# Attention and a mixture of experts on one core: fewer transfers, a column of sums instead of a wide one, and V weighted in one visit

### Which function is being tuned?

```python
# x: 8 x 512 x 128, 16 heads of 8, 8 experts of capacity 512, top 2
xn = layernorm(x)
q, k, v = xn @ Wq, xn @ Wk, xn @ Wv            # per head; rope on q and k
scores = q @ k.T / sqrt(8), causal
attn = softmax(scores) @ v @ Wo
h = relu(disp @ ew1 + eb1); eo = h @ ew2 + eb2  # rows dispatched by the router's top 2
y = eo[ids, pos] * (probs * keep), summed over the 2
out = x + attn + y
```

### What was edited?

Queries reach memory in one transfer a batch and come back in one broadcast transfer a quad. Keys are stored with parts inside, and each of three loads fills 24 adjacent partitions. The negated maxima are made on VectorE before the transpose, in two halves of a 32-column tile; one bf16 matmul turns both, ScalarE copies them, and one transfer takes both rows to Q. A quad's output goes in one transfer to memory. From there the row sums come back as 128 x 64, are inverted, are stored, and come back broadcast. The last batch's outputs don't go that way: TensorE turns them, VectorE scales them by the row, and TensorE turns them back. V is weighted in one visit, at unit 6, and not in two at units 4 and 8.

```diff
-    q_dram = nc.dram_tensor("q_dram", (B, DK, PARTS, HEADS, S), BF16, kind="Internal").ap()
-    k_dram = nc.dram_tensor("k_dram", (B, PARTS, DK, HEADS, S), BF16, kind="Internal").ap()
+    q_dram = nc.dram_tensor("q_dram", (B, PARTS, DK, HEADS, S), BF16, kind="Internal").ap()
+    k_dram = nc.dram_tensor("k_dram", (B, DK, PARTS, HEADS, S), BF16, kind="Internal").ap()
+    o_dram = nc.dram_tensor("o_dram", (B, HEADS, VW, S), F32, kind="Internal").ap()
+    r_dram = nc.dram_tensor("r_dram", (B, HEADS, S), F32, kind="Internal").ap()
...
-        negm = sb("negm", [16, 2, 2, P], BF16)
+        negs = sb("negs", [P, 2, 2, 16], BF16)
+        negm = sb("negm", [32, 2, P], BF16)
...
-        oT = sb("oT", [P, 2, S])
-        den = sb("den", [P, 2, S])
+        oT = sb("oT", [P, S])
+        dcomp = sb("dcomp", [P, 64])
+        rcomp = sb("rcomp", [P, 64])
+        rbc = sb("rbc", [P, S])
...
+                if w == 0:
+                    sp.dma_start(q_dram[b].rearrange("i d h n -> (d h) i n"), parts[:, 0]).then_inc(s["qk_stored"], 16)
+                else:
+                    for k in range(PARTS):
+                        sp.dma_start(k_dram[b, :, k], parts[:, 1, k, :]).then_inc(s["qk_stored"], 16)
+            def load_slot(b, j):
+                sp.wait_ge(s["qk_stored"], 64 * b + 64)
+                q = q_dram[b].rearrange("i d h n -> (i d) h n")[:, 4 * j:4 * j + 4, :]
+                q = q.rearrange("r (o h) n -> r o (h n)", o=1).broadcast_to([PARTS * DK, PARTS, 4 * S])
+                sp.dma_start(Q[0:MROW, j].rearrange("p h n -> p (h n)"), q).then_inc(slot_loaded[j], 16)
                 for i in range(PARTS):
-                    dst = q_dram[b, :, i] if w == 0 else k_dram[b, i]
-                    sp.dma_start(dst, parts[:, w, i, :]).then_inc(s["qk_stored"], 16)
-            def load_slot(b, j):
-                sp.wait_ge(s["qk_stored"], 96 * b + 96)
-                for k in range(PARTS):
-                    src = q_dram[b].rearrange("d i h n -> (d i) h n")[:, 4 * j:4 * j + 4, :]
-                    sp.dma_start(Q[k * PARTS * DK:(k + 1) * PARTS * DK, j], src).then_inc(slot_loaded[j], 16)
-                for i in range(PARTS):
-                    src = k_dram[b].rearrange("k d h n -> (k d) h n")[:, 4 * j:4 * j + 4, :]
-                    sp.dma_start(K[i:MROW:PARTS, j], src).then_inc(slot_loaded[j], 16)
+                    k = k_dram[b].rearrange("d k h n -> (d k) h n")[:, 4 * j:4 * j + 4, :]
+                    sp.dma_start(K[i * PARTS * DK:(i + 1) * PARTS * DK, j], k).then_inc(slot_loaded[j], 16)
             def next_slot(b, j):
@@ -252,21 +261,34 @@
                 g = QUADS * b + j
                 sp.wait_ge(s["negm_ready"], g + 1)
-                for k in range(2):
-                    sp.dma_start(Q[MROW + k:MROW + k + 1, j].rearrange("p h (t q) -> p (h t) q", q=P),
-                                 negm[:, j % 2, k, :]).then_inc(m_loaded[j], 16)
+                sp.dma_start(Q[MROW:MROW + 2, j].rearrange("k h (t q) -> k (h t) q", q=P),
+                             negm[:, j % 2, :]).then_inc(m_loaded[j], 16)
             def store_o(b, j):
                 g = QUADS * b + j
                 sp.wait_ge(s["o_copied"], g + 1)
-                at_least(sp, s["out_ready"], b - 1)
-                for dst, r in ((oT, 0), (den, DK)):
-                    for h in range(4):
-                        row = (4 * j + h) * DK
-                        sp.dma_start(dst[row:row + DK, b % 2, :],
-                                     osb[VW * h + r:VW * h + r + DK, j % 2, :]).then_inc(o_stored[j % 2], 16)
+                sp.dma_start(o_dram[b, 4 * j:4 * j + 4].rearrange("h r n -> (h r) n"), osb[:, j % 2, :]).then_inc(o_stored[j % 2], 16)
+            def load_o(b):
+                for p in range(2):
+                    sp.wait_ge(o_stored[p], 16 * (2 * b + 2))
+                at_least(sp, s["rec_ready"], b)
+                sp.dma_start(dcomp[:], o_dram[b, :, DK].rearrange("h (a n) -> h a n", n=64)).then_inc(s["d_loaded"], 16)
+                at_least(sp, s["out_ready"], b)
+                sp.dma_start(oT[:], o_dram[b, :, 0:DK, :]).then_inc(s["o_loaded"], 16)
+            def store_recip(b):
+                sp.wait_ge(s["rec_ready"], b + 1)
+                sp.dma_start(r_dram[b].rearrange("h (a n) -> (h a) n", n=64), rcomp[:]).then_inc(s["rec_stored"], 16)
+            def load_recip(b):
+                sp.wait_ge(s["rec_stored"], 16 * b + 16)
+                at_least(sp, s["on_ready"], b)
+                src = r_dram[b].rearrange("h (o n) -> h o n", o=1).broadcast_to([HEADS, DK, S])
+                sp.dma_start(rbc[:], src).then_inc(s["rbc_loaded"], 16)
...
+                if b > 0:
+                    load_o(b - 1)
...
+                if not last:
+                    store_o(b, 0)
+                if b > 0:
+                    store_recip(b - 1)
                 if last:
+                    load_recip(b - 1)
                     sp.wait_ge(s["eo_added"], 16 * TS * E)
                     sp.wait_ge(s["part3"], 2 * B)
                     for i in range(4):
                         load_ffn(i)
                 else:
                     next_slot(b, 1)
-                store_o(b, 0)
+                    if b > 0:
+                        load_recip(b - 1)
+                load_max(b, 3)
                 if prep is not None:
                     store_parts(prep, 1)
-                load_max(b, 3)
+                if not last:
+                    store_o(b, 1)
                 if last:
                     for i in range(4, B):
                         load_ffn(i)
                 else:
                     next_slot(b, 2)
-                store_o(b, 1)
-                if not last:
                     load_max(b + 1, 0)
...
-            def neg_rest(b, j):
+            def negate(b, j):
                 g = QUADS * b + j
+                dve.wait_ge(s["rowmax_done"], NA * (g + 1))
+                at_least(dve, s["mt_ready"], g - 1)
+                v.tensor_scalar(negs[:, j % 2, 0, :], rmax[:, j % 2, :], -1.0, None, ALU.mult).then_inc(s["neg_first"], 1)
                 dve.wait_ge(s["neg_first"], g + 1)
-                v.scalar_tensor_tensor(out=negm[:, j % 2, 1, :], in0=bank_misc[0:16, 0:P], scalar=-1.0, in1=negm[:, j % 2, 0, :],
-                                       op0=ALU.mult, op1=ALU.subtract).then_inc(s["negm_ready"], 1)
+                v.scalar_tensor_tensor(out=negs[:, j % 2, 1, :], in0=rmax[:, j % 2, :], scalar=-1.0, in1=negs[:, j % 2, 0, :],
+                                       op0=ALU.mult, op1=ALU.subtract).then_inc(s["neg_rest"], 1)
             def finish_recip(b):
-                for p in range(2):
-                    dve.wait_ge(o_stored[p], 256 * (b + 1))
-                v.reciprocal(den[:, b % 2, :], den[:, b % 2, :]).then_inc(s["rec_ready"], 1)
+                dve.wait_ge(s["d_loaded"], 16 * b + 16)
+                at_least(dve, s["rec_stored"], 16 * b)
+                v.reciprocal(rcomp[:], dcomp[:]).then_inc(s["rec_ready"], 1)
             def finish_norm(b):
-                dve.wait_ge(s["rec_ready"], b + 1)
-                v.tensor_tensor(oT[:, b % 2, :], oT[:, b % 2, :], den[:, b % 2, :], ALU.mult).then_inc(s["on_ready"], 1)
+                dve.wait_ge(s["o_loaded"], 16 * b + 16)
+                dve.wait_ge(s["rbc_loaded"], 16 * b + 16)
+                v.tensor_tensor(oT[:], oT[:], rbc[:], ALU.mult).then_inc(s["on_ready"], 1)
...
+            def scale_o(j):
+                turned = bank_a[j % 3][:].rearrange("p (t h r) -> p t h r", t=TS, h=4)
+                rec = o_rec[:].rearrange("p (t h r) -> p t h r", t=TS, h=4)
+                dve.wait_ge(s["o_turned"], j + 1)
+                at_least(dve, s["o_scaled"], j)
+                v.reciprocal(rec, turned[:, :, :, DK:DK + 1]).then_inc(s["o_recip"], 1)
+                dve.wait_ge(s["o_recip"], j + 1)
+                if j == 0:
+                    dve.wait_ge(s["eo_added"], 16 * TS * E)
+                v.tensor_tensor(otok[:].rearrange("p (t h d) -> p t h d", t=TS, h=HEADS)[:, :, 4 * j:4 * j + 4, :],
+                                turned[:, :, :, 0:DK], rec.broadcast_to([P, TS, 4, DK]), ALU.mult).then_inc(s["o_scaled"], 1)
...
-                        if a == 3 and j < 3:
-                            neg_rest(b, j + 1)
-                        elif a == 3 and not last:
-                            neg_rest(b + 1, 0)
+                        if a == NA - 1 and j < 2:
+                            negate(b, j + 2)
+                        elif a == NA - 1 and not last:
+                            negate(b + 1, j - 2)
...
+                            if j > 1 and a == 3:
+                                scale_o(j - 2)
...
-                            if (j, a) == (1, 7):
+                            if (j, a) == (1, 9):
                                 finish_recip(b - 1)
-                            if (j, a) == (1, 9):
+                            if (j, a) == ((2, 1) if last else (2, 9)):
```

(97 more changed lines are left out.)

### Where does the old version spend its time?

The page is one execution under the profiler, slowest core; times in us unless marked ns, Lnnn a source line. Parts: engine busy times, 40 slices in busy tenths (PEclk is TensorE's granted clock), DMA queues, the critical chain, the costliest instruction groups (busy, mean ns, idle before and its releaser), DMA issues.

```text
span 585.2 us, 9862 instructions
## 1 busy us (share of the span) xinstructions
PE 484.4 (83%) x3365; PEld 259.2 (44%) x3365; DVE 380.3 (65%) x812; ACT 276.5 (47%) x518; POOL 263.5 (45%) x471
## 2 busy tenths in 40 slices
PE   4859979879987896798989888998899789977851
PEld 1324444444543443354456446554356446633311
DVE  4958858985776578556775767575856575548403
ACT  2434631544572555444645465554545463546520
POOL 4511200348795888663226731564236521664410
PEclk9979985967995898769799898998999898989775
DMA  5595300123223322424334424334343541333351
GB/s 148 141 270 153 102 1 2 42 62 110 54 54 76 100 78 61 114 58 128 85 83 90 98 80 131 89 70 104 96 95 72 129 123 26 69 70 85 83 137 29
DMA packets 61624, 52.65 MB, mean 90 GB/s; under 512 B 11584, under 2 KB 53236, under 8 KB 61576
## 3 DMA queue, kind: packets, MB, share of 16 engines
q1 hardware_dynamic: 53760, 48.29, 30.5%
q0 software_dynamic: 6656, 3.38, 4.5%
q10 hardware_dynamic: 1160, 0.37, 0.3%
HBM read 31.26 MB, written 19.33 MB: 86 GB/s over the span
## 4 chain that ended last, share of the span: by engine, by line
PE 46%; DVE 17%; SPq 15%; issue 8%; POOL 5%; DMA 4%; ACT 3%; POOLq 0%; DVEq 0%; ACTq 0%
PE bank L986 10%; SPq L268 7%; PE bank L974 7%; PE bank L953 6%; PE bank L1021 5%; DVE rmax L478 5%; DVE den L493 4%; PE bank L909 4%; POOL ffn_rows L714 3%; PE bank L934 3%; SPq L244 3%; PE bank L1014 3%; PE bank L955 3%; DMA Q<-negm 2%; SPq L241 1%
## 5 line engine op out<-in xcount | busy, mean ns | idle before, releaser
L478 DVE TENSOR_REDUCE rmax<-bank 128x1 f32<-128x384 f32 (+3 forms) x352 | 214.3, 636 | 135.1 <-PE bank L955 129.8
L830 ACT ACTIVATE probs<-bank 128x512 f32<-128x512 f32 x320 | 185.9, 598 | 215.0 <-PE bank L974 212.1
L726 POOL TENSOR_SCALAR_AFFINE_SELECT probs<-probs 128x256 f32<-128x256 f32 (+1 forms) x320 | 125.6, 472 | 223.7 <-ACT probs L830 221.6
L953 PE MATMUL bank<-K,Q 72*128 72x512 bf16 (+3 forms) x512 | 148.5, 331 | 11.0 <-DVE rmax L478 10.8
L974 PE MATMUL bank<-Q,K 74*128 74x512 bf16 (+3 forms) x512 | 132.6, 323 | 19.1 <-DMA Q<-negm 15.8
L986 PE MATMUL bank<-probs,vaug 128*32 128x512 f32 (+3 forms) x1024 | 98.2, 508 | 11.9 <-POOL probs L726 11.9
L955 PE MATMUL bank<-maskb,identb 128*128 128x128 bf16 x512 | 107.6, 237 | 0.0
L974 PEld LDWEIGHTS bank<-Q,K 74*128 74x128 bf16 x512 | 44.9, 103 | 93.5 <-issue 67.7
L698 POOL DMA_INDIRECT slot_rows<-xrow,slot x64 | 64.1, 1002 | 14.9 <-issue 14.9
L953 PEld LDWEIGHTS bank<-K,Q 72*128 72x128 bf16 x512 | 54.0, 106 | 35.9 <-DVE rmax L478 21.1
L955 PEld LDWEIGHTS bank<-maskb,identb 128*128 128x128 bf16 x512 | 55.1, 108 | 17.5 <-issue 4.8
(11 more groups left out here) (110 smaller groups left out, 417.1 us busy)
## 6 DMA issues: line engine op xcount, KB each, us to landing
Q<-q_dram SPq DMA_DIRECT2D x96, 96.0 KB
K<-k_dram SPq DMA_DIRECT2D x96, 96.0 KB
q_dram<-parts SPq DMA_DIRECT2D x24, 128.0 KB
k_dram<-parts SPq DMA_DIRECT2D x24, 128.0 KB
ffn_rows<-probs SPq DMA_DIRECT2D x9, 256.0 KB, 4.4
slot_rows<-probs SPq DMA_DIRECT2D x8, 264.0 KB, 6.5
dsp<-slot_rows SPq DMA_DIRECT2D x8, 264.0 KB, 2.9
res<-in_L_attn_x_dram SPq DMA_DIRECT2D x8, 256.0 KB, 2.9
```

What stands on the lines that cost most here:

```text
L478: v.tensor_reduce(rmax[:, j % 2, :].rearrange("p (h t) -> p h t", t=TS)[:, heads[0]:heads[-1] + 1, qt], bank_a[n % 3][:, 0:len(heads) * ke ...
L726: p.affine_select(out=tile, in_=tile, compare_op=ALU.is_ge, fill=0.0, base=0, pattern=pattern, channel_multiplier=-1).then_inc(s["probs_ma ...
L830: a.activation(probs[:, j % 2, u * 512:(u + 1) * 512], bank_b[u % 2][:], ACT.Exp, scale=SCALE).then_inc(s["exp_done"], 1)
L953: t.matmul(bank[:, i * keys:(i + 1) * keys], Q[0:MROW, j, h, qt * P:(qt + 1) * P], K[0:MROW, j, h, 0:keys], start=True, stop=False)
```

### How long did it take before?

| what | before |
|---|---|
| median of 3 runs | 587.58 us |
| the profiled execution's own time | 587.22 us |
| its span | 585.2 us |
| TensorE busy | 484.4 us (83%) |
| VectorE busy | 380.3 us (65%) |
| ScalarE busy | 276.5 us (47%) |
| GpSimd busy | 263.5 us (45%) |
| mean granted TensorE clock | 0.88 |
| chain that ended last: TensorE, VectorE, SyncE's queue, DMA | 46%, 17%, 15%, 4% |
| output issues (`oT` and `den` from `osb`) | 256, 16 KB each |

### What happened to the run time?

New time over old: 0.9042, so faster.

| | before | after |
|---|---|---|
| median of 4 runs | 586.47 us | 531.66 us |
| ratio, with its 95% interval | | 0.9042 (0.8958 to 0.9125) |
| span of the profiled execution | 585.2 us | 528.7 us |
| TensorE busy, and not busy, in it | 484.4, 100.8 us | 462.8, 65.9 us |
| mean granted TensorE clock | 0.88 | 0.927 |

What follows compares the result with a forecast made beforehand. It took the kernel as bound in turn by TensorE, nearly full in the four bodies with experts, and elsewhere by SyncE's queue and VectorE. Terms of 6, 11, 4 and 9 us made 30 of 587.6 us: 558 us, range 543 to 573.

Steps and rivals of the forecast that it cites:

- The queue: SyncE's queue: seven of eight output issues a quad go, saving 11 of 15.8 us max-row waits and 4 of 5.8 us denominator waits.
- The reciprocal: VectorE's wide reciprocal, 3.35 us in seven bodies, 23 us, becomes one of 64 columns; partly hidden by TensorE's work, so 9 us.
- The end: From last weighting to output projection: 14.1 us become about 8 us with evict, turn, scale, turn back and copy; 6 us go.
- The sum: Whole kernel: the end 6, max-row waits 11, earlier denominator waits 4 and reciprocal 9 make 30 us, of 587.6.
- One visit moves nothing by itself: Weighting V in one visit of about 2.4 us for two: no gain; score pipelines two or three banks deep pause slightly longer.
- The way to a slower end: Round trips ahead of max rows in the in-order queue, some 2 us a body, ScalarE starved: about 595 us; slower, chance 0.03.

### Why was the prediction right in direction and short in size?

The forecast was 558 us with a range of 543 to 573; 531.66 us were measured. The main cause of the gain is that TensorE no longer stood behind three late releasers: output issues in SyncE's queue, the wide reciprocal on VectorE, and GpSimd's masks of the probabilities. As these waits went, its clock rose and its own work took less time too. The parts were priced in kernels whose output is wrong. With the output in two transfers a quad alone, the kernel before took 559.59 us (27 us less). With the reciprocal on 64 columns alone it took 569.84 us (16 us less). Both took 539.62 us, and with the weighting of V moved to unit 6 besides, 528.16 us, which is the changed kernel's time within the intervals.

**The queue, right as a mechanism and short in size.** The prediction said that eight output issues of 0.66 us each hold back the denominators and the max rows, and counted 15 us for it in the bodies (11 and 4). TensorE's waits for max rows fell from 15.8 to 1.6 us. With two output transfers a quad alone the gain was 27 us: TensorE's idle time fell by 19.2 us (100.8 to 81.6), 6.6 of them at the end, and its busy time by 6.8 us (484.4 to 477.6). The last output landed 1.96 us behind its issue. The Trainium skill, "DMA: Bandwidth & Descriptors", section "Anatomy of one DMA", gives a fixed part of about 2 us, mostly until completion, for transfers that GpSimd issues; these are SyncE's, and 1.96 us is the figure measured for them. What the queue paid is the issue time before that, and it goes far more by the transfer than by the byte: 8 issues of 16 KB took 5.3 us, one of 256 KB takes 0.35 us.

**The reciprocal, right.** The prediction counted 9 us for it in the bodies; the 2.8 us of the end's reciprocal (3.35 less 0.55) make it some 12 us. With the reciprocal alone shortened, TensorE's idle time fell by 13.5 us (100.8 to 87.3), and with its busy time the gain was 16 us.

**The end, mis-sized.** The prediction put the way from last weighting to projection at 8 us, 6 us less than before. It took 3.4 us, 10.7 less: VectorE inverts 16 columns in 0.27 us and scales 128 columns in 0.30 us. Most of this is not the way over TensorE: with only the output in two transfers and the reciprocal short, the same wait was 5.9 us. And TensorE, which before ran the projection behind it in 2.06 us, runs it in 1.14 us.

**The sum, the step that failed first.** It added waits alone: 6, 11, 4 and 9 us, 30 in all, and took TensorE's busy time for a constant. For the waits this was nearly right: over the whole change TensorE's idle time fell by 34.9 us. But its busy time fell too, by 21.6 us, and that is most of what the forecast lacks. With the output in two transfers and the reciprocal short the same shows on an equal number of matmuls, 3365: idle time fell by 27.5 us (100.8 to 73.3) and busy time by 18.4 us (484.4 to 466.0). The mean granted clock rose there from 0.88 to 0.923, and busy time times clock stays within 1%, 426 and 430 us, so the same work ran at a higher clock. The granted clock before had warned of it: 0.82 to 0.84 in the second and third body, which have no experts and where TensorE stood idle for 7.9 and 9.8 us, and 0.95 in a body with experts. Nor were those bodies as full as the prediction had them: the four became 28.4 us shorter, half of the gain. What a pair of waits does shows in windows of the kernel before (length, busy us of the engines with their instructions, granted clock, DMA share, GB/s):

```profile
228.20:230.00 1.80, 0.06 (x2) 0.00 (x0) 1.04 (x1) 0.90 (x2) 1.61 (x3) 1.00 0.09 19
230.00:237.00 7.00, 3.41 (x14) 1.68 (x15) 6.69 (x9) 1.74 (x4) 4.82 (x8) 0.52 0.18 47
```

TensorE waited at 228.2 us for a max row and soon after for a maximum behind the reciprocal, and the clock granted in the 7 us from 230 was 0.52. The Trainium skill, "TensorE: Matmul & The Clock Gate", section "The HAM clock gate", says that the lower clock is the default and that activity releases it. The trace agrees: 1.00 in the changed bodies with experts, where TensorE is busy 54.5 of 56.0 us.

**"One visit moves nothing by itself", wrong.** This term the prediction put at nothing. The changed kernel with V weighted at units 4 and 8 again took 545.03 us, 13 us more than at unit 6. The prediction looked at how long a visit starves ScalarE. It did not ask what the visit waits for. In quad 0 of bodies 4 to 7 GpSimd has scatters of 1.56 us each to issue before it masks the previous quad's last probabilities and augments V, and TensorE came too early at unit 4: 19.5 us of waits, 13.7 of them in four that each end right behind those scatters, against 6.1 us in all with one visit. With two visits at units 6 and 8 the kernel took 523.67 us, so the later hour of the first visit is the cause and not the single visit. The list of waits before the change had the row already, 11.9 us in 5 waits for the masked probabilities. The size of this wait before the change understates it: in the kernel before with output transfers and reciprocal changed it was 18.4 us. The likely reason, which no run isolates, is that faster quads bring TensorE to the masks sooner.

**The way to a slower end, which didn't come.** 595 us would have needed each body to wait for a round trip. TensorE waited once, for 3.0 us in the last body, where the load of experts' rows stood between the broadcast of the reciprocals and the product. That body became only 1.0 us shorter (47.3 to 46.3 us).

### What carries over to other kernels?

Add up the waits that go, and then ask for TensorE's clock in the same stretch: where it lies under its upper level, a wait that goes gives back more than its own length, here about 60% on top (21.6 us of busy time beside 34.9 us of idle time). Price transfers of a queue that stands on the path by their number and shape, not their bytes, and look at what is queued behind them. When a use is moved later, ask what its inputs were waiting for, since two units of slack for an in-order engine with a long scatter in its way were worth 13 us. And a wait on a second releaser can grow once the first one is gone, here from 11.9 to 18.4 us.

### What did the runs show of the hardware?

- Reciprocal on VectorE in float32 took 3.35 us for 512 and 0.548 us for 64 columns, so about 6.3 ns a column ((3350 less 548) over 448), where a product of two 512-column tiles took 0.68 us in all.
- The time of one issue on SyncE hung on the shape of the transfer and hardly on its bytes: 0.62 us for 8 partitions and 16 KB within SBUF, the core's own memory, 0.35 us for 128 partitions and 256 KB from SBUF to the chip's memory, and three loads of the same keys 2.32 us onto every third partition and 1.35 us onto adjacent ones.
- With V weighted at units 4 and 8, a pause of 2.80 us in a TensorE that had been full was followed by 4.30 us at a granted clock of 0.60.
